# Delta-rule attention in two runs of 8 and 9 blocks instead of one of 17

### Which function is being tuned?

```python
def _delta_rule(q, k, v, beta):
    q = q * dk ** (-0.5)
    S0 = jnp.zeros((b, h, dk, dv), dtype=v.dtype)
    def step(S, inp):
        q_t, k_t, v_t, b_t = inp
        v_new = (v_t - jnp.einsum('bhd,bhdm->bhm', k_t, S)) * b_t[..., None]
        S = S + jnp.einsum('bhd,bhm->bhdm', k_t, v_new)
        o_t = jnp.einsum('bhd,bhdm->bhm', q_t, S)
        return (S, o_t)
...
o = o * jax.lax.rsqrt(jnp.mean(o * o, axis=-1, keepdims=True) + EPS) * o_norm_w
out = o.transpose(0, 2, 1, 3).reshape(b, l, HIDDEN) @ Wo.T
```

### What was edited?

The blocks are split into part 0 with blocks 0 to 7 (`NA` = 8) and part 1 with blocks 8 to 16 (`NB` = 9). Grams, `AP`, `YT`, `Yc`, `kb`, `UO` and the semaphores of each exist once for each part. VectorE solves the triangle of part 0, then that of part 1; the copy of part 0, its W and its sequence are ordered only behind the first triangle. VectorE takes up the W results of part 0 inside steps 7 to 10 of the second triangle. In the first run ScalarE scales all four key heads, makes the value rows and masks the state, which VectorE and GpSimd partly did before. The second run starts with W of part 1, and puts the state of block 7 back into PSUM by a matmul with the identity. The 16 copies of part 1 are all issued by the sync engine; before, it and ScalarE issued 8 each. The key norms and scaled keys come earlier (steps 4 to 7 of the first triangle, before: steps 8 to 14). The value rows `Vc` now lie where `h` is; `h` is stored to DRAM (`h_kept`) during the first stage and loaded back in the second run. The loads of `w3` wait for `ot_done` 15 instead of 10.

```diff
-KB = 8
+KB = 4
 HALVES = ((0, NC // 2), (NC // 2, NC - NC // 2))
+NA, NB = HALVES[0][1], HALVES[1][1]
...
+        h_kept = nc.dram_tensor("h_kept", [P, 2 * B, C], F32).ap()
...
-        Vc = cut(VCH, [G, NC, HD])
+        Vc = h[:, :, :].rearrange("p n c -> p (n c)").rearrange("p (g c d) -> p g c d", g=G, c=NC)
...
# sync engine
+                sp.wait_ge(x1_ready, b + 1)
+                sp.dma_start(h_kept[:, TT * b:TT * (b + 1), :], h[:, TT * b:TT * (b + 1), :]).then_inc(h_saved, 16)
...
             for s in range(NS):
-                sp.wait_ge(gp_taken, 5 * s + 5)
...
+                grams_out(s, 0, 2)
+                grams_out(s, 1, 5)
                 if s:
-                    grams_in(s - 1)
-            grams_in(NS - 1)
+                    grams_in(s - 1, 0)
+            grams_in(NS - 1, 0)
+            for s in range(NS):
+                grams_in(s, 1)
...
+            def inverse_in(p, pairs):
+
+                for g in pairs:
+                    sp.dma_start(Yc[p][:, g // 4, g % 4].rearrange("p c r -> p (c r)"),
+                                 YT[p][HG * g:HG * g + HG].rearrange("p t c r -> p t (c r)")).then_inc(yc_loaded[p], 16)
+
+            sp.wait_ge(yt_ready, 1)
+            inverse_in(0, range(0, G, 2))
+            sp.wait_ge(yt_ready, 2)
+            inverse_in(1, range(G))
+
+            sp.wait_ge(vb_act, NA)
+            sp.wait_ge(vb_dve, NB)
+            sp.wait_ge(vb_pool, NB)
+            sp.dma_start(h[:, 0:2 * B, :], h_kept).then_inc(h_back, 16)
+            sp.dma_start(h[0:B, NTILE - 1, :], cls_tok.partition_broadcast(B)).then_inc(h_back, 16)
...
-            sp.wait_ge(ot_done, 10)
+            sp.wait_ge(ot_done, 15)
...
# ScalarE
+            def state_masked(c):
+
+                act.wait_ge(b_done, c + 1)
+                for r in range(HG // 2):
+                    last = nc.scalar.mul(
+                        SBD.rearrange("p (s j) (r d) -> p j s r d", s=NS, d=HD)[:, :, :, r],
+                        ps[:, 4:8, 0:2 * P].rearrange("p j (s r d) -> p j s r d", s=NS, d=HD)[:, :, :, r],
+                        mask4[:, r, 0:1])
+                last.then_inc(s_act, 1)
+
+            def value_rows(c):
+
+                if c >= 2:
+                    act.wait_ge(vo_done, c - 1)
+                for r in range(HG // 2):
+                    last = nc.scalar.mul(vb[c % 2][:, :, r, :], Vc[:, :, c, :], mask4[:, r, 0:1])
+                last.then_inc(vb_act, 1)
...
+            weights_of(0, range(4))
+            act.wait_ge(vc_loaded, 16 * NS)
+            value_rows(0)
+            value_rows(1)
+            for c in range(NA):
+                updates_out(c)
+                state_masked(c)
+                if c + 2 < NA:
+                    value_rows(c + 2)
+            weights_of(1, range(2))
+            for c in range(NA, NC):
+                updates_out(c)
                 act.wait_ge(u_ready, 2 * c + 2)
...
# VectorE
+            def triangle(p):
+
+                A, Pm, Y = AP[p][:, 0:CH], AP[p][:, CH:], YT[p]
+                subbed = added = 0
+                for j in range(CH):
+                    if p == 0 and j == 3:
+                        diagonal(1)
+                    if p == 0 and 4 <= j < 8:
+                        keys_scaled(j - 4)
+                    if p == 1 and 7 <= j < 7 + NA // 2:
+                        weights_in(2 * (j - 7))
...
+            dve.wait_ge(yt_zero, 1)
+            norms()
+            factors()
+            dve.wait_ge(vt_done, 10)
+            diagonal(0)
+            prepared(0)
+            triangle(0)
+            prepared(1)
+            triangle(1)
             dve.wait_ge(kc_loaded, 16 * NS)
-            for c in range(NC):
+            for c in range(NA, NC):
                 key_rows_free(dve, c)
...
# TensorE
+            def state_back():
+
+                for j in range(4):
+                    mm(ps[:, 4 + j, 0:2 * P], ident[:, :], SBD.rearrange("p (s j) x -> p j s x", s=NS)[:, j],
+                       start=True, stop=False, skip_group_check=True)
+
+            for p, (c0, n) in enumerate(HALVES):
+                weights_of(p)
+                pe.wait_ge(ws_ready, c0 + n)
+                pe.wait_ge(wt_taken, c0 + n)
+                if p:
+                    state_back()
+                for c in range(c0, c0 + n):
+                    values(c)
+                    if c:
+                        from_state(c)
+                    if c < NC - 1:
+                        to_state(c)
```

More of the change, by code:

```diff
@@ L175, in vit_block @@
         staged = [cut(TAIL + SET * s, [HG, NC, CH]) for s in range(2)]
-        vt = [cut(R2 + SET * s, [HG, NC, HD]) for s in range(2)]
+        vt = [cut(TAIL + SET * s, [HG, NC, HD]) for s in range(2)]
         nv, nt = [cut(R2 + 3 * SET + 544 * n, [NS * NC * HG]) for n in range(2)]
@@ L179, in vit_block @@
         KT = cut(R2, [NS, NC, HG * HD])
[L180 to L186, removed]
@@ L187, in vit_block, with diagonals @@
-        bp, rr, rt, rv = [cut(VCH + 2448 + TP * n, [NC, CH]) for n in range(4)]
-        Yc = cut(RINGS, [NS, 4, NC, 2 * CH])
+        AP = [cut(RINGS + 2 * CH * CH * c, [2 * CH, n, CH]) for c, n in HALVES]
+        YT = [cut(R3 + 2 * CH * CH * c, [CH, n, 2 * CH]) for c, n in HALVES]
+        def diagonals(at, n, w):
+            x = n * w
+            return arena[:, at:at + CH * (x + 1)].rearrange("p (t x) -> p t x", x=x + 1)[:, :, 0:x].rearrange(
+                "p t (c r) -> p c t r", r=w)[:, :, :, 0]
@@ L189, in vit_block @@
+        YTd = [diagonals(R3 + 2 * CH * CH * c, n, 2 * CH) for c, n in HALVES]
+        Gd = [diagonals(RINGS + 2 * CH * CH * c, n, CH) for c, n in HALVES]
+        tmps = [VCH, VCH + 64 * NB]
+        bp, rr, rv = [[cut(VCH + 136 * NB + TP * k + CH * c, [n, CH]) for c, n in HALVES] for k in range(3)]
+        Yc = [cut(RINGS + 2 * CH * CH * c, [NS, 4, n, 2 * CH]) for c, n in HALVES]
         Kc = cut(TAIL, [G, NC, HD])
-        Vc = cut(VCH, [G, NC, HD])
-        kb = [cut(R3 + 1024 * (c % KB), [G, HG // 2, HD]) for c in range(NC)]
+        Vc = h[:, :, :].rearrange("p n c -> p (n c)").rearrange("p (g c d) -> p g c d", g=G, c=NC)
@@ L192, in vit_block @@
+        kb = [cut(R3 + 2 * CH * CH * c0 + 1024 * (k % KB), [G, HG // 2, HD]) for c0, n in HALVES for k in range(n)]
         ws = [cut(43520 + 512 * n, [NS, 2, HALF]) for n in range(2)]
[L193 to L197, removed]
+        SBD = cut(VCH + 136 * NB, [G, HALF])
+        vb = [cut(VCH + 136 * NB + 1024 * (1 + n), [G, HG // 2, HD]) for n in range(2)]
@@ L198, in vit_block @@
+        UO = [cut(R3 + 2 * CH * CH * c, [NS, n, P]) for c, n in HALVES]
+        U4 = [cut(R3 + 2 * CH * CH * c, [NS, n, 2, HALF]) for c, n in HALVES]
         oT = cut(36912, [G, TP])
@@ L313, in vit_block @@
         gp_taken = sem("gp_taken")
-        gp_stored = [sem(f"gp_stored{s}") for s in range(2)]
-        ap_loaded = sem("ap_loaded")
+        gp_stored = [[sem(f"gp_stored{p}{s}") for s in range(2)] for p in range(2)]
+        ap_loaded = [sem(f"ap_loaded{p}") for p in range(2)]
+        h_saved = sem("h_saved")
+        h_back = sem("h_back")
         sq_ready = sem("sq_ready")
@@ L321, in vit_block @@
         vt_taken = sem("vt_taken")
-        vt_stored = sem("vt_stored")
+        vt_stored = [sem(f"vt_stored{s}") for s in range(2)]
         kt_done = sem("kt_done")
@@ L331, in vit_block @@
         yt_ready = sem("yt_ready")
-        yc_loaded = sem("yc_loaded")
+        yc_loaded = [sem(f"yc_loaded{p}") for p in range(2)]
         kbd_act = sem("kbd_act")
@@ L344, in vit_block @@
         vb_pool = sem("vb_pool")
+        vb_act = sem("vb_act")
         vo_done = sem("vo_done")
@@ L526, in _ @@
                              k_rows[4 * s:4 * s + 4].rearrange("g h t x -> (h t) g x")).then_inc(kc_loaded, 16)
[L528 to L532, removed]
+            sp.wait_ge(h_saved, 16 * B)
+            for o in range(2):
+                sp.wait_ge(vt_stored[o], 16 * (G // 2))
             for s in range(NS):
@@ L671, in _ @@
             pool.wait_ge(vc_loaded, 16 * NS)
[L672 to L677, removed]
+            for c in range(NA, NC):
+                pool.wait_ge(vo_done, c - 1)
                 for r in (2, 3):
@@ L814, in _ @@
                 if s >= 2:
-                    act.wait_ge(gp_stored[s % 2], 64)
+                    for p in range(2):
+                        act.wait_ge(gp_stored[p][s % 2], 64)
                 gram_out(s, range(0, 2))
@@ L821, in _ @@
                     key_blocks(act, nc.scalar.mul, 2 * s + 3, (5, 6, 7)).then_inc(kbd_act, 1)
[L822 to L833, removed]
             for s in range(NS):
@@ L838, in _, with diagonal_near @@
             nc.scalar.activation(ny[:, :], nv[:, :], ACT.Ln).then_inc(act_step, 1)
-            act.wait_ge(act_step, 3)
+            act.wait_ge(act_step, 2)
             nc.scalar.activation(ny[:, :], ny[:, :], ACT.Exp, scale=-0.5).then_inc(nv_near, 1)
+            def diagonal_near(p):
```

(222 more changed lines are left out.)

131 lines of the change are left out of this document (51 added, 80 removed).

### What does the profiler show before the change?

One profiled execution on the slowest core, in us unless ns is written; L12 is line 12 of the kernel. 1 busy time (PEld: TensorE's weight loads), 2 busy tenths in 40 slices (PEclk: granted clock), 3 DMA queues, 4 the chain that ended last, 5 costly groups with the idle time before them and its releaser, 6 DMA issues.

```text
span 892.5 us, 18867 instructions
## 1 busy us (share of the span) xinstructions
PE 566.2 (63%) x7188; PEld 402.0 (45%) x7189; DVE 433.1 (49%) x1037; ACT 285.5 (32%) x613; POOL 177.4 (20%) x214
## 2 busy tenths in 40 slices
PE   2887868756613140005666666781999999999960
PEld 2655646534513130004555555561566666666640
DVE  2698797877419998004444446665111111111106
ACT  1045454537813040006522223110323333323323
POOL 3222222110200000006233310176011111111112
PEclk9898999878955575557955557875899999999995
DMA  5000000000990016653000009623111111111117
GB/s 150 24 25 25 25 25 24 1 2 1 241 255 8 1 18 87 177 123 99 4 5 5 4 6 380 196 101 132 30 48 47 41 47 47 41 47 47 42 38 275
DMA packets 48804, 64.63 MB, mean 72 GB/s; under 512 B 7352, under 2 KB 38104, under 8 KB 48608
## 3 DMA queue, kind: packets, MB, share of 16 engines
q1 hardware_dynamic: 44128, 51.94, 20.6%
q0 software_dynamic: 3520, 9.49, 3.0%
q10 hardware_dynamic: 1088, 2.23, 1.2%
HBM read 37.49 MB, written 21.56 MB: 66 GB/s over the span
## 4 chain that ended last, share of the span: by engine, by line
PE 49%; DVE 20%; issue 10%; DMA 7%; SPq 6%; ACT 4%; POOL 2%; DVEq 0%; POOLq 0%; ACTq 0%
PE ps L1751 16%; PE ps L1766 8%; DVE arena L1143 4%; DVE arena L1066 3%; PE ps L1500 3%; SPq L530 3%; PE ps L1663 3%; PE ps L1686 2%; PE ps L1627 2%; PE ps L1469 2%; PE ps L1649 2%; PE ps L1759 2%; PE ps L1609 2%; DMA arena<-arena 2%; ACT arena L449 2%
## 5 line engine op out<-in xcount | busy, mean ns | idle before, releaser
L1751 PE MATMUL ps<-arena 128*128 x320 | 152.6, 601 | 1.1 <-ACT arena L926 1.1
L1416 DVE TENSOR_TENSOR pair_id<-other,arena 128x1 uint32<-128x1 f32 x40 | 6.4, 159 | 182.0 <-DMA pair_out<-arena,pair_id 182.0
L701 POOL DMA_INDIRECT pair_out<-arena,pair_id x40 | 38.4, 960 | 206.7 <-ACT arena L941 203.7
L1751 PEld LDWEIGHTS ps<-arena 128*128 128x128 f32 x320 | 58.5, 193 | 43.7 <-issue 41.8
L1766 PE MATMUL ps<-arena 128*128 x320 | 75.8, 380 | 0.8 <-ACT arena L936 0.8
L1609 PE MATMUL ps<-arena 64*32 64x64 f32 x1088 | 16.6, 235 | 83.8 <-DVE arena L1220 77.7
L1066 DVE SCALAR_TENSOR_TENSOR arena<-arena,taps 128x257 f32<-128x257 f32 x144 | 64.2, 515 | 10.2 <-ACT arena L748 10.2
L1766 PEld LDWEIGHTS ps<-arena 128*128 128x128 f32 x320 | 57.8, 191 | 7.6 <-issue 1.5
L1500 PE MATMUL ps<-arena 128*128 128x257 f32 (+1 forms) x192 | 54.3, 428 | 5.3 <-ACT arena L737 4.9
L1609 PEld LDWEIGHTS ps<-arena 64*32 64x32 f32 x1088 | 12.8, 111 | 87.7 <-issue 87.6
L669 POOL TENSOR_SCALAR arena<-arena,minus 128x256 f32<-128x256 f32 x17 | 15.8, 944 | 162.1 <-DMA arena<-arena 160.6
(11 more groups left out here) (211 smaller groups left out, 1103.7 us busy)
## 6 DMA issues: line engine op xcount, KB each, us to landing
arena<-in_W SPq DMA_DIRECT2D x24, 512.0 KB, 9.3
arena<-expert_in SPq DMA_DIRECT2D x40, 129.0 KB, 2.1
gram<-arena SPq DMA_DIRECT2D x16, 272.0 KB, 6.0
arena<-gram SPq DMA_DIRECT2D x4, 1088.0 KB, 11.4
arena<-pair_out SPq DMA_DIRECT2D x8, 512.0 KB, 6.7
v_rows<-arena SPq DMA_DIRECT2D x16, 136.0 KB, 7.5
k_rows<-arena SPq DMA_DIRECT2D x16, 136.0 KB, 4.1
arena<-arena ACTq DMA_DIRECT2D x8, 272.0 KB
```

The source lines that it names most:

```text
L701: nc.gpsimd.indirect_dma_start(out=pair_out, out_offset=bass.IndirectOffsetOnAxis(ap=pair_id[:, j.slot:j.slot + 1], axis=0), in_=ys[:, j.s ...
L1751: last = mm(ps[:, bank + j.slot, :], xsT[:, j.slot, c * P:(c + 1) * P], w[:, ds(e, 1), c, :].rearrange("p o f -> p (o f)"), start=(c == 0) ...
```

### How fast was the old version?

| | |
|---|---|
| time, median of 3 runs (lowest to highest) | 892.62 us (890.68 to 894.83) |
| the profiled execution: its time, its span | 894.27 us, 892.5 us |
| busy in the span: TensorE, VectorE, ScalarE, GpSimd | 566.2, 433.1, 285.5, 177.4 us |
| granted TensorE clock, mean, share of full speed | 0.786 |
| costliest line: TensorE matmuls of the experts, L1751, x320 | 152.6 us |
| DMA over the span | 64.63 MB, mean 72 GB/s |
| chain that ended last: TensorE, VectorE, issue, DMA | 49%, 20%, 10%, 7% |

### Faster or slower?

The kernel now needs 5.2% less time.

The changed kernel takes 845.97 us (median of 4 runs, 845.57 to 849.69), the kernel before 893.11 us (4 runs): ratio 0.9483, 95% interval 0.9448 to 0.9518, so 47.1 us less. The profiled execution of the changed kernel took 849.69 us, the slowest of its four, and its span is 847.7 us; the two profiles thus differ by 44.8 us of span, and some 2 us of the gain cannot be looked for in them.

The account below looks back on a forecast made before the run. The prediction took a chain of hardly overlapping stages as the bound; running copy, W and sequence of blocks 0 to 7 beside the second triangle ends the sequences at about 502 instead of 535 us, about 31 gained: 862 us, range 848 to 884.

Parts of the forecast that it names:

- The kernel before is a chain of stages that hardly overlap: Between 351 and 540 us: 57 us for key rows and copy of the inverse, W 41 us, sequence 91 us.
- The split costs about 7 us of fixed time on VectorE: Triangles on VectorE: about 0.12 us fixed per instruction, some 7 us over the 60 repeated ones.
- First triangle prepared from about 266, ended near 317: Triangle of part 0: prepared from about 266 us, ending near 317, with norms and scaled keys still in it.
- The copy of part 0 lands near 347: Copy after the first triangle: half of the 40 us, behind the loads of key and value rows, landing near 347.
- W of part 0 ends near 372, second triangle near 384, its copy hidden: W shares VectorE with the second triangle; that triangle's copy of 20 to 30 us lands before 422, so is hidden.
- The ways to slower: VectorE waits for a late W, or the copy on one queue takes 50 us: Second triangle and its 16 copies: second run starts 30 to 40 us later, about 900 us; slower by over 0.5%: 0.07.
- The first sequence takes 50 us, 6.3 a block: Sequence of blocks 0 to 7: 6.3 us a block with 4.2 of ScalarE, 50 us in all, to 422.
- Second run until about 502: Blocks 8 to 16: W 23 to 25 us, sequence 50 to 55, until about 502, where before about 535.
- The rest stays: Everything after the sequences: unchanged in length, leaving about 31 us gained.

### Why was the prediction too high: 862 us foretold, 845.97 measured?

The direction was right, and so was the main reason; two terms of the sum were too long. The stages are the triangle (VectorE's solve in 16 steps), the copy of its result into TensorE's layout, W (the matrices that correct keys and queries) and the sequence (state from block to block); each comes once for part 0 (blocks 0 to 7) and once for part 1 (blocks 8 to 16).

The main cause of the gain is that copy, W and sequence of blocks 0 to 7 run beside the second triangle. With the change complete, except that the copy of part 0 waited for the second triangle, the kernel took 884.28 us; with the overlap, 845.97. That is 38 of the 47 us. The other 9 to 10 us are what the rest of the change nets. The trace of the version without the overlap, against the kernel before, shows how: the wait between the last triangle and the first W is 18.9 instead of 53.3 us, with half of the copy gone from it and the key rows in place; against that the triangles start 11.3 us later, take 6.8 us more from start to end, and W and sequence take 10.1 us more. So the sequences end 6 us earlier in that pair of profiles. With the key norms and scaled keys moved to earlier steps of the one triangle, and nothing else, the kernel gained 5.6 us.

Point by point, against the trace of the changed kernel:

- *The kernel before is a chain of stages that hardly overlap.* Held. When the overlap was taken away and W began 43.9 us later, the sequences ended 37.1 us later (528.45 against 491.32). The 57 us that I gave the key rows and the copy were 53.3, as the triangle of the kernel before ended at 354.0.
- *The split costs about 7 us of fixed time on VectorE.* Nearly. In the version without the overlap the two triangles take 43.9 and 37.8 us, 81.7 together, against 80.2 before. But those 80.2 hold 3.3 us of norms, which now stand elsewhere, so the steps cost 4.7 us more; preparing twice costs 1.0 us more. That is some 6 us.
- *First triangle prepared from about 266, ended near 317.* Missed by 11 us in the bad direction: it was prepared from 278.5 and ended at 327.7. I had left out that the norms now stand ahead of the first triangle (the section on the change puts them into its steps 4 to 7, where only the scaled keys are), and that their matmuls run while the grams (the key and query products) move through DRAM. TensorE paused among them for 15.9 us in all; with the matmuls held until the grams had landed, each pause was 1.56 us, but the kernel took 858.54 us.
- *The copy of part 0 lands near 347.* It landed at 347.15, but by luck, as two errors cancel: it started 11 us later and took 19.5 instead of 30 us. I had queued it behind the loads of key and value rows; those were issued from 314.1 to 321.1, before the copy began.
- *W of part 0 ends near 372, second triangle near 384, its copy hidden.* Held: 371.2 and 381.8; the copy took 29.3 us, at the top of the 20 to 30 that I gave it, and landed 4.7 us before the first sequence ended. For W this is in part luck. I took 41 us, 2.4 a block, from the kernel before, where W took 36.0 us, 2.1 a block; and a block became dearer, 3.0 us, as W waited for triangle steps on VectorE (24.0 us for 8 blocks, 19.2 without them).
- *The ways to slower: VectorE waits for a late W, or the copy on one queue takes 50 us.* Neither came. VectorE waited 5.3 us in the second triangle, and the 16 copies took 29.3 us.
- *The first sequence takes 50 us, 6.3 a block.* This is a step that failed, by its size: 44.8 us, 5.6 a block. I had put 4.2 us of ScalarE on the path of every block, by adding mean durations, and some 2.1 us of TensorE. In the chain of waits ScalarE has 16.8 of the 44.5 us from the first to the last matmul, 2.1 a block, and TensorE with its pauses the other 3.5: I had ScalarE some 17 us too long over the 8 blocks, and TensorE some 11 us too short. The four value rows of a block, which I put at 2.0 us, take 1.58, and stand in the chain in only four of the eight blocks; of the two copies, put at 0.74, at most 0.27 us do. The four state masks, put at 1.48, take 1.57 and stand in it in six.
- *Second run until about 502.* Its parts lay within what I wrote, 24.0 of 23 to 25 and 51.3 of 50 to 55 us, but the sum took the upper end of both, 80 instead of 75.3. With the 5 us from the first sequence this put the end of the sequences at 502, and they ended at 491.3.
- *The rest stays.* Nearly: from the end of the sequences to the end of the span it is 356.4 instead of 358.0 us.

The failed step is thus the sum behind the copy. The first sequence was put 5.2 us too long, as all of ScalarE's work was counted into the path of every block; the second run was put 4.7 us too long; and W of part 0 ended 0.8 us earlier than said, 10.7 us together. Of the remaining 5 us, 2 were lost where I turned 535 less 502 into 31, 1.6 are in the rest, and the median lies lower against its profile than before. The range ended at 848, 2 us above the time.

One block of the first sequence in the chain of waits of the changed kernel, with ScalarE's masks (L932) and value rows (L943):

```profile
379.74 1.30 PE ps L1783 x61
381.06 1.57 ACT arena L932 x4
382.63 1.58 ACT arena L943 x4
384.53 0.70 PE ps L1783 x24
```

ScalarE's masks and value rows are on the chain for 3.15 us of such a block, then TensorE; VectorE, which masked the state before, is not on it.

### What carries over to other kernels?

Where a serial chain has an engine that works alone in one stage and stands idle in the next, consider cutting the data into two parts and running the later stages of the first beside the early stage of the second. Here this was worth 38 us of the 43 that the second triangle takes by itself, even though the cut costs some 6 us of instruction time. It gave less than 43 also because an engine shared by both branches makes one wait for the other: W took 24.0 us beside the triangle and 19.2 without it.

When such a change also moves other steps, build the version with everything but the overlap: it tells the overlap from the rest in one run.

For a chain of short instructions on one engine, take the time from start to start and not the mean duration, which counts the overlap of neighbours twice: four masks of 474 ns mean took 1.57 us, not 1.90. Then ask which of them are on the path at all.

### What did the runs show of the hardware?

In the 544 short matmuls of the key norms TensorE paused after every 128 or so, with their 128 weight loads. When the matmuls were held until the grams (the key and query products, which go through DRAM) had landed, and the DMA queues showed nothing but instruction packets, the pause was 1.56 us each time. In the changed kernel, with grams moving, it was 0.29, 6.22 and 7.59 us, and then, when they had landed, 1.83 us. In both stretches the DMA queues show four packets of the instruction queue (columns: packets, MB, share of 16 engines), first in the changed kernel, 244.6 to 268.9 us, then in the kernel that held the matmuls back, 263.5 to 278.5 us:

```profile
q1 hardware_dynamic: 1891, 4.24, 78.8%
q8 instruction: 4, 0.07, 1.3%
```

```profile
q8 instruction: 4, 0.07, 1.7%
```

That the pauses are waits for instructions, which the transfers delay, is read from this coincidence: what was shown is that two of the pauses between the same matmuls are four to five times longer while other transfers keep the DMA engines busy (78.8% in the first stretch), and that holding the matmuls back until these were over cost 12.6 us of kernel time. The Trainium skill, in "Runtime: NRT & Kernel Launch", section "Instruction fetch mechanics", says that instructions are refilled in blocks of 256 by a DMA queue, and that crossing a block's border is "mostly hidden". The spacing agrees with this case, 128 matmuls and 128 loads between pauses; the hiding does not, for such short matmuls (about 15 ns from start to start, 1.89 us for 128), and the measurement decides.
